# Slot weights prepared once, the head buffer of the attention zeroed ahead, the residual loaded early, the result stored in halves

**Profile.** The page is one execution under the profiler, slowest core; times in us unless marked ns, Lnnn a source line. Parts: engine busy times, 40 slices in busy tenths (PEclk is TensorE's granted clock), DMA queues, the critical chain, the costliest instruction groups (busy, mean ns, idle before and its releaser), DMA issues. The chain is left out here.

```text
span 2344.6 us, 40819 instructions
## 1 busy us (share of the span) xinstructions
PE 2071.9 (88%) x14811; PEld 1244.3 (53%) x14811; DVE 1887.4 (80%) x2585; ACT 1789.3 (76%) x3062; POOL 1653.5 (71%) x1448
## 2 busy tenths in 40 slices
PE   5889898998989898998989898998874879999987
PEld 2445455454545455454545455554432657777765
DVE  6788889898888888898988889898878656666655
ACT  3998898989898998988898898989854434454453
POOL 2789889898989889898989889898976153223110
PEclk9999999999999999999999999999986989999999
DMA  7340504133240515142240505142306000000012
GB/s 238 76 113 23 127 16 121 53 93 80 56 114 23 145 36 123 55 99 73 64 113 23 127 11 126 46 100 62 75 9 224 1 12 19 11 19 12 11 40 72
DMA packets 112125, 166.45 MB, mean 71 GB/s; under 512 B 13107, under 2 KB 58419, under 8 KB 111541
## 3 DMA queue, kind: packets, MB, share of 16 engines
q1 hardware_dynamic: 111924, 163.86, 26.9%
HBM read 125.53 MB, written 34.08 MB: 68 GB/s over the span
## 5 line engine op out<-in xcount | busy, mean ns | idle before, releaser
L632 POOL TENSOR_TENSOR h<-h,C_rep 128x512 f32<-128x512 f32 x1021 | 1271.8, 1284 | 196.2 <-ACT h_carry L541 196.2
L407 DVE TENSOR_TENSOR_SCAN h<-decay,h_carry,psum 128x512 f32<-128x512 f32 x768 | 955.8, 1271 | 126.4 <-PE psum L763 95.4
L533 ACT ACTIVATE decay<-dt_rep,A 128x512 f32<-128x512 f32 x1024 | 729.2, 713 | 97.9 <-DVE h L407 93.5
L763 PEld LDWEIGHTS psum<-ident,u_B 128*128 128x128 f32 x4096 | 479.0, 142 | 559.0 <-DVE h L407 306.6
L763 PE MATMUL psum<-ident,u_B 128*128 128x128 f32 x4096 | 633.0, 281 | 137.8 <-DVE h L407 105.8
L555 ACT ACTIVATE u_B<-u_tok,B_tok 128x512 f32<-128x512 f32 x832 | 589.1, 709 | 64.2 <-PE psum L763 46.5
L407 DVE TENSOR_TENSOR_SCAN h<-decay,zero,psum 128x512 f32<-128x512 f32 x256 | 318.7, 1271 | 50.1 <-PE psum L763 34.6
L776 PE MATMUL psum<-h,state_sum 128*32 128x512 f32 x2048 | 281.0, 621 | 3.9 <-POOL h L632 3.7
L621 POOL TENSOR_TENSOR u_B<-u_tok,B_tok 128x512 f32<-128x512 f32 x192 | 201.1, 1047 | 19.1 <-DVE u_tok L377 19.1
L686 PE MATMUL psum<-x_dt_gated,tap_diag 128*128 128x512 f32 x384 | 189.2, 597 | 0.0
L1760 DVE TENSOR_REDUCE a_row_max<-a_psum 128x4 f32<-128x512 f32 x128 | 87.6, 685 | 88.3 <-PE a_psum L1904 88.3
(11 more groups left out here) (229 smaller groups left out, 2590.1 us busy)
## 6 DMA issues: line engine op xcount, KB each, us to landing
dt_rep<-dt_rows SPq DMA_DIRECT2D x256, 256.0 KB, 5.6
C_rep<-C_rows SPq DMA_DIRECT2D x256, 64.0 KB, 2.0
dt_rows<-x_dt_gated SPq DMA_DIRECT2D x32, 512.0 KB, 4.9
residual<-mamba_residual SPq DMA_DIRECT2D x16, 512.0 KB, 4.0
mamba_residual<-residual SPq DMA_DIRECT2D x16, 512.0 KB, 2.9
x_tok<-mamba_residual SPq DMA_DIRECT2D x15, 512.0 KB, 4.4
f_gru_weights<-in_slot_gru_dram SPq DMA_DIRECT2D x2, 2176.0 KB
u_B<-in_x_dram SPq DMA_DIRECT2D x8, 512.0 KB, 9.1
```

The lines of the kernel that those rows point to most:

```text
L407: dve.tensor_tensor_scan(h[:, slot(u)], dec[:, u % DEC], PS[:, u % 2], first, ALU.mult, ALU.add)\
L533: act.activation(dec[:, u % DEC], dtr[:, k % EG], ACT.Exp, scale=A[:, s // STEPS, k:k + 1]).then_inc(S["decay"], 1)
L632: pool.tensor_tensor(h[:, slot(u)], h[:, slot(u)], crep[:, k // EG], ALU.mult).then_inc(S["hc"], 1)
L763: ins = pe.transpose(PS[:, u % 2, tb * P:(tb + 1) * P], pr[:, f % 2, tb, eg], ident[:])
```

**Starting point.**

| | us |
|---|---|
| median of 3 runs (2342.45 to 2348.56) | 2347.48 |
| the profiled execution's own time | 2346.57 |
| its span | 2344.6 |
| first slot stage: first instruction | 1760.80 |
| attention: first instruction | 1883.43 |
| second slot stage: first instruction | 2260.58 |
| last VectorE addition of the result ends | 2337.50 |

**Computes.**

```python
x = x + mamba(layernorm(x), ...)
x = x + slots(layernorm(x), ...)
x = x + attention(layernorm(x), ...)
x = x + slots(layernorm(x), ...)      # the same weights as above

# slots
S = slot_init * slot_scale                                   # 64 slots, 256 wide
h = gelu(concat(x, mean(S)) @ w1.T + b1)
alpha = softmax over the top 8 of (h @ w2.T + b2) / (|tau| + 0.1)
gi = (alpha.T @ x) / sum(alpha)
gx = gi @ gru_wih.T + gru_bih;  gh = S @ gru_whh.T + gru_bhh
r, z = sigmoid(xr + hr), sigmoid(xz + hz)
n = tanh(xn + r * hn);  S_new = (1 - z) * n + z * S
out = (alpha @ (S_new @ wv.T + bv)) @ wo.T + bo
```

**Patch.** In the first slot stage TensorE computes three products of weights after the hidden layers of groups 0, 1 and 2: the candidate's part and the output bias (`hb`), `wv`·`wo` (`wvo`), and the slots' part of the gates with both biases (`gp`, new). They are kept in SBUF, and the second slot stage reads them. The gates start from one product of the identity with `gp`. Half of the `q_by_head` buffer lies in a new tile `k_work`, which both slot stages use for features, hidden layer and logits; ScalarE writes zeros to it at the end of the first slot stage. The transfers by head signal per half of the heads. The first three quarters of the Mamba residual are loaded into `k_r` during Mamba's last step; `k_r` shares its place with one half of Mamba's `u_B`. The result is stored in 16 transfers of half the size, in place of 8.

```diff
@@ mamba
+                        if s == ALL:
+                            at(sp, "b", UNITS * ALL - EG)
+                            for g in range(EARLY):                       # EARLY = 3
+                                sp.dma_start(kept_r[:, 8 * g:8 * (g + 1)], r.rearrange("(g i p) d -> g p i d", i=8, p=P)[g])\
+                                    .then_inc(S["r_out"], 16)
                         at(sp, "res", 2 * s)
@@ slots, SyncE
-                    for hf in range(2):
-                        sp.dma_start(rr[:, HG_ * hf:HG_ * (hf + 1)], rv[0][:, HG_ * hf:HG_ * (hf + 1)]).then_inc(r_ld[G * hf], 16)
-                    sp.dma_start(rr[:, TG:2 * TG], rv[1]).then_inc(r_ld[1], 16)
...
-                        if g > 1:
+                        if g >= EARLY:
                             sp.dma_start(rr[:, TG * g:TG * (g + 1)], rv[g]).then_inc(r_ld[g], 16)
...
-                    for n in range(NT // HG_):
-                        sp.wait_ge(S["y"], (n + 1) * HG_ // 2)
-                        sp.dma_start(ov[n], xa[:, HG_ * n:HG_ * (n + 1)]).then_inc(S["stored"], 16)
+                    for n in range(NT // 2):
+                        four = xa[:, HG_ * (n // 2):HG_ * (n // 2 + 1)].rearrange("p (j i) d -> p i j d", i=2)
+                        sp.wait_ge(S["y"], n + 1)
+                        sp.dma_start(ov[n // 2].rearrange("p (j i) d -> p i j d", i=2)[:, n % 2], four[:, n % 2]).then_inc(S["stored"], 16)
@@ slots, ScalarE
-                    if g == PREP:                                        # PREP = 0 if normed else 1
+                    if normed and g == 0:
                         act.wait_ge(S["pre_mm"], 1)
                         act.activation(hb[:].rearrange("p a d -> p (a d)"), PS[:, 7], ACT.Copy).then_inc(S["pre"], 1)
-                    if g == PREP + 1:
+                    if normed and g == 1:
                         act.wait_ge(S["wvo_mm"], 1)
                         act.activation(wvo[:].rearrange("p k d -> p (k d)"), PS[:, 7], ACT.Copy).then_inc(S["wvo"], 1)
+                    if normed and g == 2:
+                        act.wait_ge(S["gp_mm"], 1)
+                        act.activation(gp[:], PS[:, 7], ACT.Copy).then_inc(S["gp"], 1)
...
+                if normed:
+                    act.wait_ge(S["const"], 2)
+                    act.wait_ge(S["l_mm"], G)
+                    act.wait_ge(S["mask"], G)
+                    act.activation(keep.work[:], minus[:, 0:1].to_broadcast([P, CH * P * NH]), ACT.Copy, scale=0.0)
@@ slots, TensorE
                 def prepare_gates():
-                    pe.wait_ge(S["xnT"], 4 * G - 2)
+                    pe.wait_ge(S["wvo"], 1)
                     for kt in range(KT):
-                        pe.matmul(PS[:, 0], S0T[:, kt], U[:, U_HH + kt * 3 * D:U_HH + kt * 3 * D + 2 * D],
+                        pe.matmul(PS[:, 7], S0T[:, kt], U[:, U_HH + kt * 3 * D:U_HH + kt * 3 * D + 2 * D],
                                   start=(kt == 0), stop=False)
-
-                def gate_biases():
+                    bias(PS[:, 7], B_HH, 2 * D, False, False)
+                    bias(PS[:, 7], B_IH, 2 * D, False, True).then_inc(S["gp_mm"], 1)
+
+                def gates():
                     pe.wait_ge(S["xnT"], 4 * G)
-                    bias(PS[:, 0], B_HH, 2 * D, False, False)
-                    bias(PS[:, 0], B_IH, 2 * D, False, False)
+                    pe.matmul(PS[:, 0], ident[:], gp[:], start=True, stop=False)
                     bias(PS[:, 2, 0:D], B_IH + 2 * D, D, True, False)
...
                 for g in range(G):
                     hidden(g)
-                    if g == PREP:
-                        prepare_candidate()
-                    if g == PREP + 1:
-                        prepare_values()
+                    if normed and g < G - 1:
+                        (prepare_candidate, prepare_values, prepare_gates)[g]()
                     features(g + 1)
-                    if g == G - 1:
-                        prepare_gates()
                     logits(g)
@@ attention
-        qS = sb("q_by_head", [P, 2, NH, C])
+        qS = (keep.work[:].rearrange("p (h t) -> p h t", h=NH), sb("q_by_head", [P, NH, C])[:])
...
-                        sp.dma_start(qS[rows, s % 2, h], qF[rows, h // FH]).then_inc(S["qS"], 16)
+                        sp.dma_start(qS[s % 2][rows, h], qF[rows, h // FH]).then_inc(S["qS%d" % (h // FH)], 16)
...
-                pool.wait_ge(S["zero"], 1)
-                pool.memset(qS[:, 1], 0.0).then_inc(S["zero"], 1)
+                pool.memset(qS[1], 0.0).then_inc(S["zero"], 1)
...
-                dve.memset(qS[:, 0], 0.0).then_inc(S["zero"], 1)
...
                     if u == 0:
-                        pe.wait_ge(S["qS"], 16 * NH * (s + 1))
+                        pe.wait_ge(S["qS0"], 16 * FH * (s + 1))
...
+                    if u == 2:
+                        pe.wait_ge(S["qS1"], 16 * FH * (s + 1))
```

More of the change, by code:

```diff
@@ L50 @@
 LAST_V = 3
+EARLY = 3
 AFTER_P = [sum(j < SG * (tb + 1) for j in ON_POOL) for tb in range(TB)]
@@ L129, in link, with mamba @@
         self.wait()
-def mamba(nc, x, r, weights, consts):
+def mamba(nc, x, r, weights, consts, kept_r):
     wx_in, wz_in, wo_in, wp_in, dtw_in, skip_in, taps_in, small_in, alog_in = weights
@@ L156, in mamba @@
         uT = sb("u_tok", [P, TB, DI])
-        pr = sb("u_B", [P, 2, TB, EG, P])
+        pr = (kept_r[:].rearrange("p t d -> p (t d)").rearrange("p (i g c) -> p i g c", i=TB, g=EG), sb("u_B", [P, TB, EG, P])[:])
         crep = sb("C_rep", [P, NG, T])
@@ L177, in mamba @@
         nm = sb("ln_shift", [P, TB])
-        x0 = pr[:, 1].rearrange("p a b c -> p (a b c)").rearrange("p (g i d) -> p g i d", g=STEPS, i=TB)
+        x0 = pr[1].rearrange("p a b c -> p (a b c)").rearrange("p (g i d) -> p g i d", g=STEPS, i=TB)
         st0 = h[:, 0, 0:6 * TB * STEPS].rearrange("p (g i c) -> p g i c", g=STEPS, i=TB)
@@ L187, in mamba @@
         g = dt
-        names = ("x0_stats x0_var x0_rstd r0 r0_st const ident a_ld sely zero x_ld r_ld r_st c_st dt_st dt_st2 w_x w_z w_o w_p w_dt w_skip w_taps A_exp A half stats rs nm xh tp hT x_mm "
+        names = ("x0_stats x0_var x0_rstd r0 r0_st const ident a_ld sely zero x_ld r_ld r_st r_out c_st dt_st dt_st2 w_x w_z w_o w_p w_dt w_skip w_taps A_exp A half stats rs nm xh tp hT x_mm "
                  "x_ev conv_mm conv halo xp_mm dbl silu z_mm z_ev sz dt_mm dt_raw dt bt_mm bt xcT_mm xcT dtT_mm uT skip_mm decay "
@@ L305, in _ @@
                 sp.wait_ge(S["r_st"], 16 * ALL)
+                sp.wait_ge(S["r_out"], 16 * EARLY)
             @block.vector
@@ L554, in product @@
                         at(act, "b", EG * (f - 1))
-                    act.activation(pr[:, f % 2, tb, :, EW * n:EW * (n + 1)],
+                    act.activation(pr[f % 2][:, tb, :, EW * n:EW * (n + 1)],
                                    uT[:, tb].rearrange("p (g e) -> p g e", e=EW), ACT.Copy,
@@ L620, in product @@
                     at(pool, "b", EG * (f - 1))
-                    pool.tensor_tensor(pr[:, f % 2, tb, :, EW * n:EW * (n + 1)],
+                    pool.tensor_tensor(pr[f % 2][:, tb, :, EW * n:EW * (n + 1)],
                                        uT[:, tb].rearrange("p (g e) -> p g e", e=EW),
@@ L762, in inject @@
                     for tb in range(TB):
-                        ins = pe.transpose(PS[:, u % 2, tb * P:(tb + 1) * P], pr[:, f % 2, tb, eg], ident[:])
+                        ins = pe.transpose(PS[:, u % 2, tb * P:(tb + 1) * P], pr[f % 2][:, tb, eg], ident[:])
                     ins.then_inc(S["b"], 1)
@@ L904, in slots @@
     X_AT = [min(2 * g + 2, 2 * G - 1) if normed else g for g in range(G)]
-    PREP = 0 if normed else 1
     BIAS_V = (0,)
@@ L936, in slots @@
             rs, nm = (a[:].rearrange("p (g i) -> p g i", g=G) for a in (keep.rs, keep.nm))
-        xnT = sb("xn_feat", [P, 2, KT, TG * P])
-        hT = sb("hidden_feat", [P, 2, TG * P])
-        lg = sb("logits", [P, G, TG, SL])
+        n_x, n_h = 2 * KT * TG * P, 2 * TG * P
+        xnT = keep.work[:, 0:n_x].rearrange("p (a k t) -> p a k t", a=2, k=KT)
+        hT = keep.work[:, n_x:n_x + n_h].rearrange("p (a t) -> p a t", a=2)
+        lg = keep.work[:, n_x + n_h:n_x + n_h + NT * SL].rearrange("p (g i s) -> p g i s", g=G, i=TG)
         top = sb("top8", [P, G, TG, TOPK])
@@ L947, in slots @@
         giT = sb("slot_input_feat", [P, KT, P])
-        hb = sb("hidden_new_and_out_bias", [P, 2, D])
-        wvo = sb("value_out_weights", [P, KT, D])
+        hb, wvo, gp = keep.hb, keep.wvo, keep.gp
         rz = sb("gates", [P, 2 * D])
@@ L1080, in r_moments @@
                     if g < G:
-                        moments(R_AT[g], rr, g, r_ld)
+                        moments(R_AT[g], rr, g, r_ld if g >= EARLY else None)
                 def add_bias(g):
@@ L1194, in _ @@
                 dve.wait_ge(S["rz_s"], 1)
-                dve.wait_ge(S["pre"], 1)
+                if normed:
+                    dve.wait_ge(S["pre"], 1)
```

(41 more changed lines are left out.)

4 lines of the change are left out of this document (2 added, 2 removed).

**Estimate beforehand.** Where the change acts, short serial stretches between stages and TensorE's order inside the slot stages were taken to set the end. Terms -5 + 3.6 - 6.3 - 4.9 - 1.3 - 0.7 = -14.6 us gave 2333 us, range 2327 to 2340 us.

**Outcome.** The edit saved 0.68% of the run time.

The changed kernel took 2333.14 us (median of 6 runs), the kernel before 2345.9 us (median of 6). The ratio is 0.9932, with a 95% interval of 0.9921 to 0.9944: faster by 0.56% to 0.79%. The two medians lie 12.8 us apart, which is 0.54% (a ratio of 0.9946), so the ratio and its interval put the gain a little higher than the medians do. One run of the changed kernel took 2945.94 us at a mean granted clock of 0.677; the ratio leaves it out, and the other five lie between 2327.45 and 2333.48 us.

What follows compares the result with a forecast made beforehand.

Steps and rivals of the forecast that it cites:

- Residual loaded ahead: First slot stage's start: VectorE's 3.81 us wait goes and transfers of x and weights start earlier, -5 us.
- Gate product ahead of the logits of group 2: First slot stage: the new product on TensorE delays logits VectorE already waits 3.67 us for, +3.6 us.
- Fewer biases: Both slot stages: part of the 2.43 us of biases goes, about -0.5 us in the first, -0.8 us in the second.
- Attention: Attention's start: first scores follow the value products at once, -5.3 us; no gap in which TensorE's clock falls, -1 us.
- Second slot stage: TensorE's chain loses candidate's weights (3.2 us) and value weights (1.73 us), -4.9 us; stores in halves start earlier, -0.7 us.
- Mamba: Mamba's own work is untouched, so no term for it in the sum.
- the way to a slower kernel: Transfers set first stage's start, groups 2 and 3 delayed 6 us, other limits later: about 2352 us; slower by over 0.3%: 0.03.

**Why the prediction was right.**

The forecast was 2333 us from a sum of -14.6 us. Measured were 2333.14 us in the median, and -12.9 us between the two traces. That the two totals agree to 0.2 us is luck: the sum was taken off 2347.48 us, the median of three runs of the kernel before, and with three more runs that median is 2345.9 us, so the sum was 1.7 to 1.8 us too large. The main cause of the gain lies in two places. At the start of the attention the first scores no longer wait for all 16 transfers by head: with that start put back as it was the kernel took 2340.06 us in place of 2333.14 us (0.9959 and 0.9932 of the kernel before), and the attention 378.8 us in place of 372.0 us. In the second slot stage 4.9 us of products of weights left TensorE's chain: with the weights computed in both stages again that stage took 83.3 us in place of 78.1 us. The kernel as a whole took 2333.24 us then, hardly more than 2333.14 us. In its trace Mamba, the first slot stage and the attention came out 7 us shorter, 4.4 us of it in Mamba, whose work is the same. In the first slot stage the gate product, which the second stage now reads ready-made, cost 3.4 us. The early load of the residual took 6.0 us off the head of the first slot stage, and a slower stretch behind it gave most of that back. Point by point:

- **Residual loaded ahead, forecast -5 us.** Measured -6.0 us up to the product of the residual and its weights (17.1 us after the stage's start before, 11.1 us after). With the load put back into the slot stage that product came 5.3 us later. The term held at the head. The length of the stage did not show it: it was 121.3 us with the load put back and 121.5 us without, for in that trace the clock was at 1.00 where it had been at 0.50 and 0.74. The logits of group 2 came 3.4 us sooner after those of group 1, and the stage ended 2.2 us sooner after those of group 3. Whether the clock does so in every execution, one trace can't tell.
- **Gate product ahead of the logits of group 2, forecast +3.6 us.** Measured +3.4 us: VectorE waited 7.07 us there in place of 3.67 us. The size was right for this trace, but the argument (work put ahead of a wait adds its whole duration) holds at the low clock only. The rows of group 3 are there 4.25 us after VectorE's start on the logits of group 1, and without the product TensorE takes them up then (before, with the product moved, and with the weights in both stages alike). In the changed kernel it came to them after 7.64 us, in the kernel with the residual loaded in the slot stage after 4.25 us, with the product in the same place and the clock at 1.00. From VectorE's start on the logits of group 1 to its start on those of group 2 the kernels with the product in that place took 8.0, 11.3, 11.3, 11.4 and 12.8 us, the longer the lower TensorE's granted clock was in that stretch; in the one trace at full clock, the one with 8.0 us, the product cost nothing. With the product moved behind the hidden layer of group 3 the interval was 8.0 us, and the kernel took 2325.77 us.
- **Fewer biases, forecast -0.5 us in the first and -0.8 us in the second slot stage.** This step failed. The products did shrink (2.43 us to 1.67 us in the second stage), but the gather ahead of them ran at the low clock: 5.33 us for 32 products in place of 3.63 us in the second stage, and 5.42 us in place of 3.70 us in the first, at a granted clock of 0.67 in place of 1.00. From VectorE's start on the last logits to its division by the sums of the slots the first stage took 13.0 us in place of 11.5 us. So this part of the first stage grew by 1.5 us where the forecast took 0.5 us off. In the second stage the kernel before had its slow stretch a little later (its second gather took 4.26 us in place of 3.65 us), the whole took 22.3 us in both, and none of the 0.8 us arrived. Why the clock was low there stays open.
- **Attention, forecast -5.3 us and -1 us for the clock.** Measured -5.2 us in all. The first term held, with 4.7 us at the first scores (20.2 us to 15.5 us). The second failed: the granted clock fell to 0.76 and 0.55 in the two stretches of 5 us from 1900 on, after a wait of 1.92 us for the second half of the heads (before it had been 0.80 and 0.50 there). So the gap became shorter and did not go. The clock at the start of the stage counts too: from 5 to 10 us into it the kernel before had 0.91 and the changed one 0.76, and the first 16 products with the attention's weights took 9.46 us in place of 8.72 us. In two kernels with the same attention, the gate product moved in one and the weights computed twice in the other, the clock there was 0.89 and 0.91, the first scores came at 14.9 and 14.8 us, and the attention took 370.4 and 370.3 us, 6.8 and 6.9 us less than before. The prediction also laid the wait on the zeroing first. It was the single signal: with the zeroing alone put back the first scores stayed at 15.5 us, and with the single signal alone put back they came at 18.7 us. With both put back they came at 20.2 us, so the zeroing is worth 1.5 us beside the single signal.
- **Second slot stage, forecast -4.9 us from the weights and -0.7 us from the stores.** Measured -5.15 us up to the logits of group 2, and -0.7 us from the end of the last addition to the end of the span (7.1 us to 6.4 us). The end is 6.4 us in all seven traces of kernels with the stores in halves. The store was not tried alone.
- **Mamba, forecast 0.** The trace has -0.7 us. It took 1755.7 to 1763.2 us in seven traces of kernels with the same compute there, and the 1760.8 us of the kernel before lie within that, so this can't be told from scatter.

So the total came out within 2 us of the sum because the gains were read from the right waits, and because misses cancelled in part. Against the gain went 2.0 us at the biases and the gather of the first stage, 0.8 us at those of the second and 1.1 us in the attention. For it went 1.0 us at the head of the first stage, 0.2 us at the gate product, 0.2 us at the products of the second, and 0.7 us in Mamba. Of the way to a slower kernel that the prediction named, only the delay of the logits of group 2 came, with 3.4 us in place of 6 us: the head of the first stage did get shorter, and both later stages did too.

How much of the gain each part of the change is worth in the total is less clear than in the stages. Four kernels had one part put back each: the residual loaded in the slot stage, the weights computed in both stages, the zeroing inside the attention, or one signal for all 16 transfers. Their ratios to the kernel before are 0.9940 to 0.9945 against 0.9932 of the changed kernel, with intervals that overlap, and the plain medians of the changed kernel and the kernel before give 0.9946. So their totals can't be told apart. Only two go further, with intervals that just touch that of the changed kernel: the attention's whole start put back (0.9959) and the gate product moved (0.9907).

TensorE's clock is what moves between these traces. Stretches of 4 us show a granted clock of 0.50 or 1.00, and values between them where it changed within the stretch. The Trainium skill, in "TensorE: Matmul & The Clock Gate", section "Part 1: The HAM clock gate", states the same two levels, 1.2 and 2.4 GHz, and says that the default state is throttled and that activity releases it; the two levels in these stretches, 0.50 and 1.00, agree.

**What to carry to other kernels.**

When a wait ends with the last of many small transfers, give the consumer a signal for the part that it needs first, before making the transfers start earlier: here the halves brought the first scores forward by 4.7 us with the zeroing still in place. Work that a stage can do "on the side" belongs behind the instructions that another engine waits for. Ahead of them it was free in one trace here and cost 3.3 to 4.8 us in four others, depending on the clock. Where TensorE's clock changes within a stage, compare where each stretch begins and ends, and don't take the stage's length in one trace for the effect.

**What the hardware showed that was not expected.**

- The same instructions met different clocks in different traces. Ahead of the logits of group 3 TensorE idled 2.12 or 2.13 us in five kernels. In three of them the clock was low right after it (the first gather took 5.38 to 5.42 us). In the other two, one with the residual loaded in the slot stage and one with the attention's start as before, the logits took 1.97 us and the first gather 3.70 us, at full clock. The idle stretch itself was expected to be the cause of the slow gather, and it is not enough. The Trainium skill, in "TensorE: Matmul & The Clock Gate", section "Part 1: The HAM clock gate", calls the number of slow products at the start of a kernel "run-variable". No run here shows that for the start; the traces show such variation at places far into a kernel.
- Mamba, 1760 us of the same work, differed by 7.5 us between traces, more than any single part of this change is worth.
- An idle stretch can come dearer than a product that fills it. In the kernel with the weights computed in both slot stages TensorE came to the rows of group 3 at full clock and early, waited 3.63 us and then ran the next two sets of products in 2.47 and 3.51 us in place of 1.97 and 1.90 us. From VectorE's start on the logits of group 1 to its start on those of group 2 it took 10.1 us there. In the kernel with the residual loaded in the slot stage, also at full clock from the logits of group 1 on, the gate product filled the same stretch, and it took 8.0 us. This is one trace each.
